# A graph attention and expert block on one core: one-hots on ScalarE, weights in PSUM, a three-part bfloat16 look-up

## The chip, the core and the metric

One core of a Trainium2 chip runs the kernel. TensorE (PE; its weight loads are shown apart as PEld), VectorE (DVE), ScalarE (ACT), GpSimd (POOL) and SyncE (SP, which issues DMAs) each work through their own instructions in order, and wait for each other through semaphores. The metric is the time of one execution on the device in microseconds. Three executions before the change took 2002.38, 2004.0 and 2011.26 us; the median is 2004.0.

## What is computed

A graph attention layer over 6250 nodes and 100000 edges (sorted by `dst`, arbitrary in `src`), and then an expert layer whose two experts are chosen once for all tokens. Cut to what matters here:

```python
h = (layernorm(x) @ W).reshape(N, 4, 64)               # N = 6250
h_l, h_r = (a_l * h).sum(-1), (a_r * h).sum(-1)
e = leaky_relu(h_l[row] + h_r[col], 0.2)               # 100000 edges x 4 heads; row = src, col = dst
m = segment_max(e, row)
ex = exp(e - m[row])
att = ex / segment_sum(ex, row)[row]
x = x + segment_sum(att[:, :, None] * h[col], row)     # the edge stage
...
x = x + expert_layer(layernorm(x))                     # 2 of 8 experts, 256 -> 512 -> 256, GELU
```

## The kernel before

**The stages.** First the edges are packed into keys and sorted on VectorE by source node, with transposes on TensorE, while TensorE and ScalarE make the table `h_table` in HBM: for each node its 256 values of h and four values h_r, 260 floats a row. The four h_l of a node stay in SBUF, in `hl` (node within a bin of 128 on the partitions, one bin after the other along the row). Then comes the edge stage, from about 294 to 1513 us, and then the normalisation, the routing and the expert layer.

**The edge stage.** The sorted edges stand in 832 tiles of 128 edges, and every tile belongs to one bin of 128 nodes. 32 tiles make a block (26 blocks, `BLOCKS`); a block is worked on in 8 steps of 4 tiles (`STEPS`, `PER`), and two steps are a batch of one-hots (`BATCH` = 8 tiles). `rows` holds two blocks (index `u`). While block k is summed, block n = k+1 is prepared; this interleaving, written out by hand, is the function `window` of each engine:

- GpSimd (`gather`, L412): for each tile one indirect DMA that fetches 128 rows of `h_table` into `rows[u]`. The gathers of block k+2 wait, eight at a time, for the sums of block k that free their place.
- ScalarE: `copy_ids` (L496) copies the block's ids of nodes, turned onto the free axis by `turn_ids` (L629). `place_targets` (L492) sets the indices of later gathers. For each step, `onehots_t` makes transposed one-hots by an Abs (L505) and a Relu (L507). `copy_looked_up` (L513) copies the values looked up to `hls`. `weights` (L517, L519) takes the exponentials: the weights of the edges, which it writes into a column of `rows`, and a row of factors.
- TensorE: `spread` (L641) repeats the ids of a step over the partitions, into one of the PSUM banks 2 and 3. `look_up` (L651) multiplies the transposed one-hots by `hl` in float32, which gives each edge the h_l of its source. `turn_hr` (L659) transposes the h_r that the gathers of block n brought, and so waits for all of them. `turn_ends`, `turn_carries` and `turn_highest` belong to the maximum over equal sources. `sum_step` (L687) multiplies the one-hots of block k by its weighted rows, into four PSUM banks in turn.
- VectorE: `one_hot` (L1017) makes the one-hots of a batch by one comparison of 128x1024. `weigh` (L1068) multiplies the rows of a step by their weights. `rescale` (L1077) adjusts the sum of a bin that goes on from the block before. `add_up` (L1084) adds each product from PSUM to the accumulator in SBUF. In between stand the scans for the maximum of each source: `steps_up`, `tile_ends`, `carries` (its first line is L1035), `segment_maxima`, `exponents`; `exponents` ends with the argument that `weights` waits for.

**The order in TensorE's window.** After `spread_factor` and `turn_ids`: the sums of step 0, spreads 0 and 1, and then for q = 1, 2, 3 the sums of step q, each followed by look-up 2q-2, spread 2q, look-up 2q-1, spread 2q+1. Then `turn_hr`, sums of step 4, look-ups 6 and 7, `turn_ends`, sums of step 5, `turn_carries`, sums of step 6, `turn_highest`, sums of step 7.

## Time and profile before

| | before |
|---|---|
| median of three executions | 2004.0 us (2002.38 to 2011.26) |
| profiled execution: its time, its span | 2003.56 us, 2001.5 us |
| TensorE busy (weight loads) | 1405.5 us, 70% (1038.8 us, 52%) |
| VectorE busy | 1395.9 us, 70% |
| ScalarE busy | 562.2 us, 28% |
| GpSimd busy | 946.7 us, 47% |
| mean granted TensorE clock | 0.805 of full speed |

The span goes from the first to the last instruction; the execution's own time has some 2 us more around it. A share of busy time is a mean over stages: GpSimd, for one, has nothing to do before 294 us and little after 1453. The edge stage is the longest, so it is read by itself, window by window, and in each window one asks which wait ends last. Rows of the timeline merge instructions of one line that follow each other (x4 means four of them), so that the duration of such a row includes the gaps between them.

### The profile page before, as it was taken

The page shows a single profiled execution, that of the slowest core. Times are in us where ns is not written, and L with a number is a line of the kernel's source. Part 1 is how long each engine was busy: PE and PEld are TensorE (multiplying, and loading weights), DVE is VectorE, ACT ScalarE, POOL GpSimd, SP SyncE. Part 2 cuts the span into 40 slices and gives each one's busy share as a digit, 9 for nine tenths or more (in the row PEclk, how much of TensorE's full clock was granted, in tenths as well). Part 3 has the DMA queues.
Part 4 walks back from the last instruction along what each step waited for, and adds up shares of the span by engine and source line. Part 5 has one row for each costly group of instructions (what it writes and reads, how often), then busy time and mean ns, then how long its engine had stood idle before and what let it go on. Part 6 is the DMA issues. An engine that isn't in the chain of part 4 may idle for free.

```text
span 2001.5 us, 26096 instructions
## 1 busy us (share of the span) xinstructions
PE 1405.5 (70%) x6292; PEld 1038.8 (52%) x6293; DVE 1395.9 (70%) x2993; ACT 562.2 (28%) x1144; POOL 946.7 (47%) x868
## 2 busy tenths in 40 slices
PE   0046654578787787777786878778861449999997
PEld 0034433456575565666565666656640126666665
DVE  8998883577787777778686787877767424455445
ACT  7723334222232322223232222223300012222221
POOL 0000017777777777777777777777705000000000
PEclk9997775677777877678787786777776669999999
DMA  5001113333333333333333333333714010000000
GB/s 160 0 19 40 40 38 90 99 98 98 97 93 99 97 98 96 97 97 93 99 95 95 99 96 99 94 96 96 88 14 128 0 47 11 21 21 15 17 21 23
DMA packets 71447, 141.38 MB, mean 71 GB/s; under 512 B 17032, under 2 KB 43974, under 8 KB 71366
## 3 DMA queue, kind: packets, MB, share of 16 engines
q0 software_dynamic: 39936, 110.81, 21.9%
q1 hardware_dynamic: 31430, 29.82, 4.6%
q14 instruction: 70, 0.57, 0.1%
q8 instruction: 11, 0.18, 0.0%
HBM read 127.51 MB, written 13.06 MB: 70 GB/s over the span
## 4 chain that ended last, share of the span: by engine, by line
issue 38%; POOL 37%; DVE 11%; PE 11%; DMA 1%; ACT 1%; DVEq 0%; POOLq 0%; ACTq 0%
POOL rows_x L412 36%; PE ps L687 4%; PE ps L599 4%; DVE arena_a L918 3%; DVE arena_a L919 3%; PE ps L651 1%; DMA rows_x<-h_table,idx 1%; DVE arena_a L879 1%; DVE arena_a L1084 1%; POOL arena_a L429 1%; PE ps L607 1%; ACT arena_b L484 1%; DVE arena_b L1017 0%; DVE rows_x L1068 0%; POOL r L433 0%
## 5 line engine op out<-in xcount | busy, mean ns | idle before, releaser
L412 POOL DMA_INDIRECT rows_x<-h_table,idx x832 | 905.8, 1089 | 545.3 <-issue 543.2
L687 PE MATMUL ps<-rows_x,arena_b 128*128 128x260 f32 x1664 | 598.8, 518 | 93.3 <-DVE rows_x L1068 48.3
L687 PEld LDWEIGHTS ps<-rows_x,arena_b 128*128 128x128 f32 x1664 | 391.4, 254 | 217.6 <-DVE arena_a L1084 78.6
L1084 DVE TENSOR_TENSOR arena_a<-arena_a,ps 128x260 f32 x832 | 351.0, 422 | 126.4 <-PE ps L687 38.9
L1068 DVE TENSOR_TENSOR rows_x<-rows_x 128x1024 f32<-128x1024 f32 x208 | 253.9, 1227 | 44.8 <-issue 34.0
L651 PEld LDWEIGHTS ps<-hl,arena_b 128*128 128x128 f32 x1664 | 238.6, 217 | 18.2 <-issue 9.9
L651 PE MATMUL ps<-hl,arena_b 128*128 x1664 | 231.9, 265 | 1.9 <-ACT arena_b L507 1.2
L433 POOL TENSOR_TENSOR r<-ve,half_col 128x4 f32<-128x4 f32 (+1 forms) x13 | 12.7, 978 | 439.7 <-DVE ve L1255 439.7
L505 ACT ACTIVATE arena_b<-ps,minus_n 128x512 f32<-128x512 f32 x208 | 141.1, 678 | 275.8 <-PE ps L641 275.8
L781 PE MATMUL ps<-arena_a,arena_b 128*128 128x512 f32 (+1 forms) x416 | 174.0, 576 | 1.3 <-ACT arena_a L563 1.2
L790 PE MATMUL ps<-arena_b,arena_a 128*128 128x256 f32 x784 | 172.7, 381 | 0.5 <-ACT arena_a L568 0.5
L790 PEld LDWEIGHTS ps<-arena_b,arena_a 128*128 128x128 f32 x784 | 147.9, 190 | 21.9 <-ACT arena_a L568 0.6
L507 ACT ACTIVATE arena_b<-arena_b,ones 128x512 f32<-128x512 f32 x208 | 150.2, 722 | 6.8
L568 ACT ACTIVATE arena_a<-ps,b_sb 128x512 f32<-128x512 f32 (+1 forms) x104 | 68.9, 663 | 257.9 <-PE ps L781 257.6
L1017 DVE TENSOR_TENSOR arena_b<-iota,slot_s 128x1024 f32<-128x1024 f32 x104 | 127.5, 1226 | 4.6 <-DVE arena_a L1077 4.3
L1250 DVE TENSOR_TENSOR arena_b<-ps,arena_a 128x256 f32<-128x256 f32 x49 | 20.8, 424 | 151.4 <-PE ps L790 151.4
L781 PEld LDWEIGHTS ps<-arena_a,arena_b 128*128 128x128 f32 x416 | 77.8, 192 | 90.6 <-issue 87.8
L659 PE MATMUL ps<-ident,rows_x 128*128 128x128 f32 x26 | 12.4, 476 | 132.2 <-DMA rows_x<-h_table,idx 132.2
L918 DVE TENSOR_TENSOR arena_a<-arena_a 128x512 f32<-128x512 f32 (+1 forms) x161 | 99.6, 619 | 5.9 <-DVE arena_a L919 1.1
L517 ACT ACTIVATE rows_x<-arg 128x128 f32<-128x128 f32 x26 | 11.2, 431 | 322.5 <-DVE arg L1061 322.5
L607 PE MATMUL ps<-ident,arena_a 128*128 128x128 f32 x120 | 22.7, 344 | 112.1 <-DVEq L937 112.1
L599 PE MATMUL ps<-wx,arena_b 128*128 128x264 f32 x200 | 79.1, 533 | 29.9 <-ACT arena_b L484 29.9
(238 smaller groups left out, 1316.6 us busy)
## 6 DMA issues: line engine op xcount, KB each, us to landing
rows_x<-h_table,idx POOLq DMA_INDIRECT x832
h_table<-arena_b SPq DMA_DIRECT2D x50, 130.0 KB, 1.9
rows_x<-in_x_dram SPq DMA_DIRECT2D x1, 6144.0 KB
out_dram<-arena_b SPq DMA_DIRECT2D x12, 512.0 KB, 2.9
rows_x<-in_x_dram SPq DMA_DIRECT2D x1, 4864.0 KB
arena_b<-in_L_ffn_W_dram SPq DMA_DIRECT2D x4, 512.0 KB, 5.4
rows_x<-in_x_dram SPq DMA_DIRECT2D x1, 1280.0 KB, 6.1
arena_a<-in_src_dram SPq DMA_DIRECT2D x1, 390.5 KB, 3.2
```

Source lines behind the costliest of these rows:

```text
L412: pool.indirect_dma_start(out=rows[:, u, t, :], out_offset=None, in_=h_table, in_offset=bass.IndirectOffsetOnAxis(ap=idx[:, u, t:t + 1], a ...
L505: act.activation(half, ps[:, 2 + w, :], ACT.Abs, scale=1.0 / STEEP, bias=minus_n[:, 0:1]).then_inc(s_abs, 1)
L507: act.activation(half, half, ACT.Relu, scale=-1.0, bias=ones[:, 0:1]).then_inc(s_oht, 1)
L599: last = pe.matmul(ps[:, 6 + u, 0:HW + H], xh_t[:, u, k, :], wx[:, k, :], start=(k == 0), stop=(k == KD - 1))
L651: last = pe.matmul(ps[:, 1, t * H:(t + 1) * H], onehot_t[:, j % 2, t % PER, :], hl[:, ds(b, 1), :].rearrange("p o h -> p (o h)"), start=Tr ...
L687: pe.matmul(ps[:, 4 + t % 4, 0:HW], onehot[:, q // 2 % 2, t % BATCH, :], rows[:, u, t, :], start=True, stop=True).then_inc(s_sum, 1)
L781: last = pe.matmul(ps[:, 2 + f % 2, 0:n * P], w1_sb[:, f // 4, k, f % 4 * P:(f % 4 + 1) * P], u_t[:, k, 0:n * P], start=(k == 0), stop=(k ...
L790: last = pe.matmul(ps[:, 4 + b, 0:D], act_t[:, u, f, b * P:(b + 1) * P], w2_sb[:, f // 4, f % 4, :], start=(f == 0), stop=(f == 7))
L918: own.add(dve.tensor_tensor(to_lo, lo, hi, ALU.min))
L1017: dve.tensor_tensor(onehot[:, w, :, :], iota_1[:, :].rearrange("p (o n) -> p o n", o=1).to_broadcast([P, BATCH, P]), at, ALU.is_equal).the ...
L1068: dve.tensor_tensor(v[:, :, :, 0:FH], v[:, :, :, 0:FH], v[:, :, :, FH:FW].to_broadcast([P, PER, H, FH]), ALU.mult).then_inc(s_msg, 1)
L1084: dve.tensor_tensor(where, where, ps[:, 4 + t % 4, 0:HW], ALU.add).then_inc(s_add, 1)
```

## The change

- `one_hot` moves from VectorE to ScalarE: for each of a batch's eight tiles an Abs of (node number - id), 128x128, then two Relu(1 - x) of 128x512, each of which releases the sums of one step. ScalarE's window is written anew around it: a batch after the copy of the ids, one ahead of steps 4 and 5 of the transposed one-hots, one ahead of the copy of the looked-up values, and one after it. Each waits until the sums have freed its place.
- `weights` writes the exponentials twice: into bank 3 of PSUM, which `weigh` on VectorE now reads, and into `rows` as before (for the sum of weights).
- `hl` is split once into three bfloat16 parts that add up to it exactly (`hl_parts`, five VectorE operations ahead of the keys' unpacking). `look_up` multiplies bfloat16 one-hots by the 12 columns of these parts, `copy_looked_up` copies 384 instead of 128 columns, and `sum_looked_up`, new on VectorE ahead of `carries`, adds the three parts.
- Bank 3 now holds the weights, so there is one bank for `spread`. TensorE's window has sums in halves of two tiles, with one look-up and one spread behind each half; look-up j stands ahead of spread j+1.

```diff
-        (onehot, onehot_t) = carve(arena_b, [(F32, [2, BATCH, P]), (F32, [2, PER, P])])
+        (onehot, onehot_t, hls, score, score_m, arg) = carve(arena_b, [
+            (F32, [2, BATCH, P]), (BF16, [2, PER, P])] + [(F32, [T, H])] * 4)
...
-                act.activation(half, ps[:, 2 + w, :], ACT.Abs, scale=1.0 / STEEP, bias=minus_n[:, 0:1]).then_inc(s_abs, 1)
+                act.activation(half, ps[:, SPREAD, :], ACT.Abs, scale=1.0 / STEEP, bias=minus_n[:, 0:1]).then_inc(s_abs, 1)
                 act.wait_ge(s_abs, n * STEPS + j + 1)
                 act.activation(half, half, ACT.Relu, scale=-1.0, bias=ones[:, 0:1]).then_inc(s_oht, 1)
+
+            def one_hot(batch, w):
+
+                for t in range(BATCH):
+                    act.activation(onehot[:, w, t, :], iota_1[:, :], ACT.Abs, scale=-1.0, bias=slot_s[:, ds(batch * BATCH + t, 1)]).then_inc(s_near, 1)
+                for k in range(2):
+                    act.wait_ge(s_near, (batch + 1) * BATCH - (1 - k) * PER)
+                    half = onehot[:, w, k * PER:(k + 1) * PER, :].rearrange("p t n -> p (t n)")
+                    act.activation(half, half, ACT.Relu, scale=-1.0, bias=ones[:, 0:1]).then_inc(s_onehot, 1)
...
             def weights(n, u):
                 act.wait_ge(s_arg, n + 1)
+                act.activation(ps[:, WEIGHTS, 0:P], arg[:, :, :].rearrange("p t h -> p (t h)"), ACT.Exp).then_inc(s_wgt, 1)
                 act.activation(rows_hf[:, u, :, :, FH], arg[:, :, :], ACT.Exp).then_inc(s_wgt, 1)
...
+            def window(k, u, gathered):
+
+                n = k + 1
+                for q in range(STEPS):
+                    if q == 0 and gathered is not None:
+                        act.wait_ge(s_gat[u], gathered * 16 * T)
+                        place_targets(n + 1, u)
+                    if q == 0:
+                        copy_ids(n, 1 - u)
+                    if q % 2 == 0:
+                        if q or gathered is not None:
+                            act.wait_ge(s_sum, k * T + q * PER)
+                        one_hot(k * (STEPS // 2) + q // 2 + 1, (q // 2 + 1) % 2)
+                    if q < 4:
+                        onehots_t(n, 2 * q)
+                        onehots_t(n, 2 * q + 1)
+                    if q == 4:
+                        copy_looked_up(n)
                 weights(n, 1 - u)
...
             def look_up(n, j, at_start=False):
...
-                    last = pe.matmul(ps[:, 1, t * H:(t + 1) * H], onehot_t[:, j % 2, t % PER, :],
-                                     hl[:, ds(b, 1), :].rearrange("p o h -> p (o h)"), start=True, stop=True, skip_group_check=True)
+                    last = pe.matmul(ps[:, 1, t * 3 * H:(t + 1) * 3 * H], onehot_t[:, j % 2, t % PER, :],
+                                     hl_parts[:, ds(b, 1), :, :].rearrange("p o s h -> p (o s h)"), start=True, stop=True, skip_group_check=True)
...
+                for q in range(4):
+                    sum_step(k, u, q, (0, PER // 2))
+                    if q:
+                        look_up(n, 2 * q - 1)
+                    spread(n, 1 - u, 2 * q)
+                    sum_step(k, u, q, (PER // 2, PER))
+                    look_up(n, 2 * q)
+                    spread(n, 1 - u, 2 * q + 1)
                 turn_hr(n, 1 - u, gathered)
...
+            def sum_looked_up(n):
+                dve.wait_ge(s_hls, n + 1)
+                dve.tensor_reduce(hls[:, :, :], hls_parts[:, :, :, :].rearrange("p t s h -> p t h s"), X, ALU.add).then_inc(s_hlsum, 1)
...
                 v = rows[:, u, q * PER:(q + 1) * PER, :].rearrange("p t (h f) -> p t h f", h=H)
-                dve.tensor_tensor(v[:, :, :, 0:FH], v[:, :, :, 0:FH], v[:, :, :, FH:FW].to_broadcast([P, PER, H, FH]), ALU.mult).then_inc(s_msg, 1)
+                w = ps[:, WEIGHTS, q * PER * H:(q + 1) * PER * H].rearrange("p (t h o) -> p t h o", h=H, o=1)
+                dve.tensor_tensor(v[:, :, :, 0:FH], v[:, :, :, 0:FH], w.to_broadcast([P, PER, H, FH]), ALU.mult).then_inc(s_msg, 1)
```

How the change moves instructions, at two places of a window. On TensorE, from the first spread of a window on (`ids_t` to `ps` is a spread, `rows_x` to `ps` a sum, `hl` or `hl_parts` to `ps` a look-up), before:

```order
L641 MATMUL ps<-ids_t,ident_b 128x128 [waits s_abs]
L641 MATMUL ps<-ids_t,ident_b 128x128 x3
L641 MATMUL ps<-ids_t,ident_b 128x128 [waits s_abs]
L641 MATMUL ps<-ids_t,ident_b 128x128 x3
L686 REGISTER_ALU [waits s_msg,s_onehot]
L687 MATMUL ps<-rows_x,arena_b 128x260 [waits s_add]
L686 REGISTER_ALU
L687 MATMUL ps<-rows_x,arena_b 128x260 [waits s_add]
L686 REGISTER_ALU
L687 MATMUL ps<-rows_x,arena_b 128x260 [waits s_add] x2
```

and after the change:

```order
L670 MATMUL ps<-ids_t,ident_b 128x128 [waits s_abs]
L670 MATMUL ps<-ids_t,ident_b 128x128 x3
L716 REGISTER_ALU
L717 MATMUL ps<-rows_x,arena_b 128x260 [waits s_add] x2
L328 REGISTER_ALU
L328 TENSOR_LOAD bins_row
L676 REGISTER_ALU
L680 ISA [waits s_hls,s_oht]
L680 MATMUL ps<-hl_parts,arena_b 128x12
```

Two spreads followed each other, with four sums ahead of the first look-up; now a look-up, which waits for ScalarE's Relu (`s_oht`), stands two sums behind the only spread that was issued.

On ScalarE, from one step of the transposed one-hots to the next (`arena_b` from `ps,minus_n` is their Abs, from `arena_b,ones` a Relu, from `iota,slot_s` the new Abs of a one-hot), steps 3 and 4 before:

```order
L505 ACTIVATE arena_b<-ps,minus_n 128x512 [waits s_look,s_spread]
L507 ACTIVATE arena_b<-arena_b,ones 128x512 [waits s_abs]
L502 REGISTER_ALU
L505 ACTIVATE arena_b<-ps,minus_n 128x512 [waits s_look,s_spread]
L507 ACTIVATE arena_b<-arena_b,ones 128x512 [waits s_abs]
```

and behind step 3 after the change:

```order
L509 ACTIVATE arena_b<-ps,minus_n 128x512 [waits s_look,s_spread]
L511 ACTIVATE arena_b<-arena_b,ones 128x512 [waits s_abs]
L560 REGISTER_ALU
L516 ISA [waits s_sum]
L516 ACTIVATE arena_b<-iota,slot_s 128x128
L516 ISA
L516 ACTIVATE arena_b<-iota,slot_s 128x128
```

Step 4 followed step 3 at once; now the eight Abs and two Relu of a one-hot batch stand between them.

## Rows read from the trace of the kernel before

**Rows 1.** The page's costliest groups: operation, count | busy us, mean ns | idle before

```profile
L412 POOL DMA_INDIRECT rows_x<-h_table,idx x832 | 905.8, 1089 | 545.3 <-issue 543.2
...
L1084 DVE TENSOR_TENSOR arena_a<-arena_a,ps 128x260 f32 x832 | 351.0, 422 | 126.4 <-PE ps L687 38.9
```

**Rows 2.** Of line L517: duration ns min/median/max, first and last start us

```profile
L517 ACT ACTIVATE rows_x<-arg x26: 427/431/437, 354.8 to 1477.8; 128x128 f32<-128x128 f32 x26
```

**Rows 3.** Timeline, 858 to 870 us: start us, us, engine, line, operation, [idle before]

```profile
858.33 1.23 DVE L1017 TENSOR_TENSOR arena_b<-iota,slot_s 128x1024 f32<-128x1024 f32 x1 [0.18 <-DVE arena_a L1077]
858.41 1.96 POOL L412 DMA_INDIRECT rows_x<-h_table,idx  x1 [0.30 <-issue]
...
868.21 2.12 DVE L1084 TENSOR_TENSOR arena_a<-arena_a,ps 128x260 f32 x4 [0.23 <-DVE step_up L1022]
...
869.10 0.95 POOL L412 DMA_INDIRECT rows_x<-h_table,idx  x1 [0.30 <-issue]
```

**Rows 4.** Timeline, first half of the window from 852.83 us

```profile
852.83 0.43 ACT L517 ACTIVATE rows_x<-arg 128x128 f32<-128x128 f32 x1 [11.82 <-DVE arg L1061]
...
853.91 0.28 ACT L496 ACTIVATE ids_t<-ps 128x128 bf16<-128x128 bf16 x1 [0.65 <-PE ps L629]
854.08 0.22 ACT L492 ACTIVATE idx<-slot_d 128x32 uint32 x1
...
856.27 3.83 PE L687 MATMUL ps<-rows_x,arena_b 128*128 128x260 f32 x8 [2.40 <-DVE rows_x L1068]
...
860.64 0.69 ACT L505 ACTIVATE arena_b<-ps,minus_n 128x512 f32<-128x512 f32 x1 [6.33 <-PE ps L641]
...
861.36 0.72 ACT L507 ACTIVATE arena_b<-arena_b,ones 128x512 f32<-128x512 f32 x1
...
864.23 0.38 PE L641 MATMUL ps<-ids_t,ident_b 128*128 128x128 bf16 x4
...
864.65 0.69 ACT L505 ACTIVATE arena_b<-ps,minus_n 128x512 f32<-128x512 f32 x1 [1.24 <-PE ps L641]
...
865.53 1.97 PE L687 MATMUL ps<-rows_x,arena_b 128*128 128x260 f32 x8
...
873.16 0.38 PE L641 MATMUL ps<-ids_t,ident_b 128*128 128x128 bf16 x4
```

**Rows 5.** Timeline, second half of that window and the next L517

```profile
877.62 0.49 PE L659 MATMUL ps<-ident,rows_x 128*128 128x128 f32 x1 [4.08 <-DMA rows_x<-h_table,idx]
...
881.53 3.42 PE L651 MATMUL ps<-hl,arena_b 128*128 x16
...
885.43 0.28 DVE L1035 COPY end_row<-ps 1x128 f32<-1x128 f32 x1 [1.73 <-PE ps L664]
...
891.69 1.22 DVE L1017 TENSOR_TENSOR arena_b<-iota,slot_s 128x1024 f32<-128x1024 f32 x1
...
897.08 0.43 ACT L517 ACTIVATE rows_x<-arg 128x128 f32<-128x128 f32 x1 [11.82 <-DVE arg L1061]
```

**Rows 6.** Timeline, second half of the last window that looks ahead

```profile
1460.34 0.50 PE L659 MATMUL ps<-ident,rows_x 128*128 128x128 f32 x1 [10.69 <-DMA rows_x<-h_table,idx]
...
1465.80 0.28 DVE L1035 COPY end_row<-ps 1x128 f32<-1x128 f32 x1
```

**Rows 7.** Timeline, the first look-up of the kernel

```profile
312.03 0.72 ACT L507 ACTIVATE arena_b<-arena_b,ones 128x512 f32<-128x512 f32 x1
...
312.90 0.37 PE L651 MATMUL ps<-hl,arena_b 128*128 x1 [1.20 <-ACT arena_b L507]
```

**Rows 8.** Timeline, where the table ends and the keys are unpacked

```profile
290.89 0.17 ACT L489 ACTIVATE hl<-ps 128x4 f32 x1
...
291.48 1.02 DVE L996 TENSOR_SCALAR arena_b<-ps 128x832 int32<-128x832 int32 x1 [1.69 <-PE ps L607]
```

**Rows 9.** Stretches of 2 us: length, busy us by engine, granted clock (PEclk), DMA

```profile
858.00:860.00 2.00, 2.00 (x7) 1.33 (x7) 1.71 (x3) 0.00 (x0) 1.70 (x2) 0.50 0.29 83
866.00:868.00 2.00, 2.00 (x14) 1.80 (x12) 1.98 (x3) 1.39 (x3) 1.39 (x3) 1.00 0.33 98
```

93 lines of the change are left out of this document (45 added, 48 removed).

## The prediction

> **What bounds the kernel now.** I read the costliest groups first, then the waits around the gathers, then one window of the edge stage in order of time. The weights of an edge block (32 tiles of 128 edges) are ready when ScalarE's exponential at L517 starts; the 26 rows of that line run from 354.8 to 1477.8 us [rows 2], so 25 windows take 1123.0 us, 44.92 us each. That is 56% of the span, and the change sits in it.
>
> GpSimd is the engine that never rests there. Its 832 gathers take 1089 ns on average, 905.8 us, and nearly all its idle time is its own issue, no wait for another engine [rows 1]. An undisturbed gather takes 0.95 us and has 0.30 us of issue before it [rows 3], 1.25 us in all, so a block of 32 costs 40.0 us. What is lost to lengthened gathers is 832 x (1.089 - 0.95) = 116 us. The rows show what lengthens them: the gather at 858.41 starts while VectorE makes a one-hot (L1017, both inputs in SBUF, 1.23 us) and takes 1.96 us, while the one at 869.10 starts inside VectorE's additions of L1084, which read one input from PSUM, and takes 0.95 us [rows 3].
>
> The other engines meet the gathers once a window, at the transpose of L659. In the window from 852.83 TensorE ends its last spread product at 873.16 + 0.38 = 873.54 [rows 4] and then stands idle 4.08 us until the gather lands at 877.62 [rows 5]. So the window has two halves: 20.7 us from L517 to the end of the spreads, and 877.62 to 897.08, 19.5 us, from the transpose to the next L517 [rows 4, 5]. Without the gather they would take 40.2 us. The gather holds the loop, but only by about 4 us; whatever frees the gather meets the second limit at once.
>
> **The gathers, freed.** Per window the change takes four one-hots off VectorE and gives the eight weighings an operand in PSUM. If an operand in PSUM leaves gathers alone, as at 869.10, a block of gathers falls from 44.9 to about 40.4 us (40.0, and 0.4 allowed for the short VectorE operations between SBUF tiles that stay). The weighing itself should cost what it costs now: with one input in PSUM, L1084 takes 422 ns for 260 elements [rows 1], and 764 more at 1.05 ns each (the 1.23 us of the 1024-wide L1017 [rows 3] less that 0.42) make 1.23 again. The Trainium skill (GPSIMD Engine Reference, 1. Specifications) says that GpSimd shares its SBUF interfaces with VectorE and contends with operations that have two SBUF inputs; the rows of these two gathers agree, and by that rule alone the edge stage would lose the whole 4.5 us a window.
>
> **First half of a window, as the new order makes it.** Before, two spread banks let ScalarE work on step j+1 while TensorE looked up step j. Now there is one bank, and spread j+1 stands behind look-up j on TensorE, which waits for ScalarE's Relu of step j. Each of the eight steps becomes one closed exchange:
> - Abs to Relu 861.36 - 860.64 = 0.72, and Relu 0.72: 1.44 us [rows 4].
> - From the end of Relu (312.03 + 0.72) to the first look-up product at 312.90: 0.15 us [rows 7].
> - Four look-up products. A bfloat16 product with 12 columns isn't in the trace. Its bounds are the four spread products, 0.38 us, and half of the sixteen float32 products of a late look-up pair at the low clock, 1.71 us [rows 4, 5]. It is nearest to the spread, which also loads bfloat16 weights for each tile; I take 0.5, and a little more at the low clock.
> - Spread of the next step to its Abs: 864.23 to 864.65, 0.42 us [rows 4], about 0.6 at the low clock.
>
> That is 2.5 us at 2.4 GHz and 2.75 at 1.2; both clocks are granted within a window (0.50 at 858 us, 1.00 at 866) [rows 9]. I take 2.63. The two sums that TensorE does in each exchange (half of 1.97 us, or of 3.83 at the low clock [rows 4]) hide behind ScalarE's 1.44 us, barely so at the low clock.
>
> The one-hots are now eight Abs of 128x128 and two Relu of 128x512 on ScalarE. Neither operation has a row of this width from SBUF with a bias column. Two small ScalarE operations start as little as 0.17 us apart (853.91 and 854.08); a 128x128 exponential from SBUF takes 0.43 [rows 4]. Back-to-back operations overlap, so I take 0.30 between these ends: 8 x 0.30 + 2 x 0.72 = 3.85 us a batch, between 2.8 and 4.9. The Trainium skill (ScalarE: Activation LUTs, What ACT_TABLE_LOAD costs) gives 280 ns + 0.833 ns an element with a bias column and 93 ns of overlap, which would make an estimated 3.8 us; its rules for kernel authors send relu to VectorE, which speaks against this move, since a batch costs VectorE 1.23 us.
>
> Where do the four batches lie? The first of a window, behind the copy of the ids, would run from about 1.6 to 5.4 us after L517. Products start 3.44 us after L517 (856.27) [rows 4]; two tiles at 0.96 and a spread of 0.55 let the first Abs start at 6.0, so this batch is hidden by 0.6 us. The second stands between Relu of step 3 and Abs of step 4, with nothing on TensorE to cover it but two sums: it is wholly on the path. The third follows Relu of step 7 and delays the copy of the looked-up values. The fourth starts after the sums of step 5 and ends before the next exponential is due.
>
> Sum: 6.0 + 3 x 2.63 + 1.44 + 3.85 + 3 x 2.63 = 27.1 us from L517 to the last spread, against 20.7. The first half grows by 6.4 us. That VectorE has two one-hots less there doesn't help, since it no longer sets the pace.
>
> **Second half.** Before, the transposed ends and the carries had to wait for two float32 look-ups, 3.42 us at the low clock [rows 5], and the carries (L1035) started 885.43 - 877.62 = 7.8 us after the transpose; in the last window that looks ahead, at a higher clock, 1465.80 - 1460.34 = 5.5 us [rows 6]. Now one bfloat16 look-up stands there. But the copy waits for ScalarE's third batch: 1.44 + 3.85 = 5.3, the copy of 384 columns 0.5 (between 0.28 for 128 [rows 4] and 0.72 for 512), then VectorE's new reduction of 384 to 128, 0.55 (between 0.28 for the 128-wide L1035 and 1.23 for 1024 [rows 3, 5]): carries at 6.4 at the earliest, and 7.2 at the low clock, where VectorE's own additions and weighing end later. So 0.6 us is gained at the low clock and 0.9 lost at the high one. The one-hot of L1017 on VectorE's path (891.69, 1.22 us [rows 5]) is gone. The half becomes 19.5 - 0.6 - 1.2 = 17.7, or 1477.8 - 1460.34 = 17.4 [rows 2, 6] plus 0.9 less 1.2 = 17.1. I take 17.3.
>
> Window: 27.1 + 17.3 = **44.4 us**. This is above the 40.4 of the freed gathers, so the gathers now wait for sums, and TensorE and ScalarE, taking turns, hold the loop.
>
> **Outside the loop.** Five new VectorE operations split hl into three parts ahead of the sorted keys. They wait for ScalarE's last copy (290.89 + 0.17 = 291.06), and the keys started at 291.48 [rows 8]; five of about 0.28 with a link between them end near 293.2: +1.7 us on the first gather (1.2 to 2.5). In the first window the gathers still lead: 0 to 5 us more, I take 3. In the last window three one-hots leave VectorE, which bounds it: -3.6 us. The table of the exponential and what comes after the edge stage stay as they are.
>
> Against the profiled execution's own time, 2003.6 us (span 2001.5; the median of the runs is 2004.0): 2003.6 + 1.7 + 3 + 25 x (44.4 - 44.92) - 3.6 = 2003.6 + 1.7 + 3 - 13 - 3.6 = **1992 us**. Against the median, 0.5% is 10 us, about what can be told from no change.
>
> **Rivals.**
> - *Gathers bind again.* If the exchange takes 2.4 us and Abs comes every 0.17, the window falls to about 24 + 16.5 = 40.7, and the gathers' 40.4 decide: 2003.6 + 1.7 - 25 x 4.5 - 3.6 = 1889 us. For it: the lower bounds. Against it: every one of them must hold.
> - *The clock stays high.* TensorE no longer idles 4 us for the gather; with exchanges of 2.5, first Abs at 5.6 and a second half of 16.9 the window is 5.6 + 15.0 + 1.44 + 3.85 + 16.9 = 42.8: 2003.6 + 1.7 + 3 - 53 - 3.6 = 1952 us. Against it: the second batch leaves TensorE idle over 3 us, and after 2.40 us of idling at 856.27 the clock was 0.50 [rows 4, 9].
> - *Slower: ScalarE's second batch and the low clock.* If the idle time behind that batch keeps the clock at 1.2 GHz to the window's end, exchanges take 2.8 and the second half 17.8: 6.0 + 16.8 + 1.44 + 3.85 + 17.8 = 45.9, or 2004.7 + 25 x (45.9 - 44.92) = 2029 us, where 2004.7 is 2003.6 and the terms outside the loop; with Abs every 0.43 us, 1.0 more in the first half and 0.8 in the second, 47.7, or 2074 us. It decides from a window of 44.9.
> - *The PSUM operand doesn't spare the gathers.* Then a block of gathers stays near 44 us, level with the exchange, and the time is within a few us of the forecast; only the gathers' rows would show it.
>
> **Chances.** Window of 43.7 to 45.1 us, 1974 to 2010 us: 0.40, of which half lies under 1994. High clock or a cheap exchange, 1905 to 1974: 0.22. Gathers bind, below 1905: 0.06. Slower, a window above 45.1: 0.32, of which 0.02 is still within 0.5%. So faster by over 0.5% 0.20 + 0.22 + 0.06 = 0.48, within 0.5% 0.22, slower 0.30. The range leaves out the gather floor and a tenth at the upper end: 1930 to 2050. Since both signs have weight, the forecast's own range is 1974 to 2010.
>
> **What would show it.** Right: gathers with a mean near 0.96 us and idle time that ends with TensorE's sums; the transpose of L659 no longer waiting for a DMA; Abs of the exchange starting every 2.5 to 2.8 us, with one gap of 3.9 us more in the middle; 25 windows of about 44. Wrong: exchanges under 2.4 or over 3.0 us, batches outside 2.8 to 4.9, gathers still lengthened inside the weighing, or a transpose that still waits for its gather.

## Result, and the profile of the changed kernel

The changed kernel takes 1938.75 us (median, 1936.21 to 1941.02), the kernel before 2003.88 (2002.38 to 2011.26) on the same chip: 0.966 times as long, interval [0.9645, 0.9683]. That is 65 us less. The forecast was 1992 us, 12 less; the measured time lies inside the range given (1930 to 2050) but below the forecast's own one (1974 to 2010).

The spans of the two profiled executions differ by 66.4 us (2001.5 and 1935.1). The exponential that makes the weights of a block (L517 before, L531 now) cuts the span in pieces:

| stretch | before | after | difference | predicted |
|---|---|---|---|---|
| start to the first exponential | 354.8 | 358.8 | +4.0 | +1.7 |
| 25 windows | 1123.0 | 1057.9 | -65.1 | -10 (+3 and -13) |
| last exponential to the last addition | 34.5 | 30.8 | -3.7 | -3.6 |
| from there to the end | 489.2 | 487.5 | -1.7 | 0 |

So the windows hold the difference. The row of L531 that answers to [rows 2] gives the second line: 1416.7 - 358.8 = 1057.9 us. The first of these windows takes 49.8 us, since the gathers lead there, and the other 24 take 42.00 on average (before 53.6 and 44.56). The two rows below are this one and the transpose that meets the gathers (L688, before L659) with what TensorE stood idle for ahead of it; columns are line, engine, operation, count: shortest, median and longest ns, first and last start:

```profile
L531 ACT ACTIVATE rows_x<-arena_b x26: 411/413/415, 358.8 to 1416.7; 128x128 f32<-128x128 f32 x26
```

```profile
L688 PE MATMUL ps<-ident,rows_x x26: 334/343/498, 350.8 to 1400.3; 128*128 128x128 f32 x26
its engine sat idle before it (us, times) until:
  DMA rows_x<-h_table,idx: 52.7, 6
```

The weight load and the product of one transpose each count, so these are 3 transposes of 26: that of the start, that of the first window, and 0.19 us in the last.

The last window stands apart, and a mean over 24 hides it: it took 48.3 us before and 41.5 after, where the 23 in the middle took 44.40 and 42.02. In both kernels the gathers of the last block land late: in mid-loop a transpose that waits starts 1.9 us after GpSimd's last gather of its block, the last one 6.9 us after it before the change and 12.0 now. In the changed kernel the DMA engines are full from 1388 to 1398 us (share 1.02, at 82 GB/s; in mid-loop 0.40 at 97, further down). The kernel before stood idle 10.69 us ahead of its last transpose [rows 6]; the changed one comes to it later in its window and loses 0.19. So of the 65 us the first window gives 3.7, the 23 in the middle 55 and the last 6.8. Why the DMA is slow there no run shows. The stretch (length, busy us of PE, PEld, DVE, ACT and POOL, granted clock, DMA share, GB/s), and the transpose (start us, us, engine, line, operation, [idle before]):

```profile
1388.20:1398.00 9.80, 7.08 (x35) 4.89 (x34) 3.80 (x8) 7.33 (x17) 0.04 (x1) 0.56 1.02 82
...
1400.27 0.39 PE L688 MATMUL ps<-ident,rows_x 128*128 128x128 f32 x1 [0.19 <-DMA rows_x<-h_table,idx]
```

The costliest groups of the page, which answer to [rows 1] (count | busy us, mean ns | idle before):

```profile
L416 POOL DMA_INDIRECT rows_x<-h_table,idx x832 | 799.0, 960 | 586.9 <-issue 538.9
...
L1122 DVE TENSOR_TENSOR arena_a<-arena_a,ps 128x260 f32 x832 | 350.8, 422 | 288.8 <-PE ps L717 218.9
...
L1106 DVE TENSOR_TENSOR rows_x<-rows_x,ps 128x1024 f32<-128x1024 f32 x208 | 251.4, 1219 | 12.0 <-ACT rows_x L531 0.7
L516 ACT ACTIVATE arena_b<-iota,slot_s 128x128 f32<-128x128 f32 x832 | 253.5, 387 | 11.5 <-PE ps L717 11.5
...
L680 PE MATMUL ps<-hl_parts,arena_b 128*128 x832 | 115.1, 184 | 140.4 <-ACT arena_b L511 140.3
...
L520 ACT ACTIVATE arena_b<-arena_b,ones 128x512 f32<-128x512 f32 x208 | 137.1, 706 | 0.0
```

A gather takes 0.960 us in place of 1.089, and VectorE's additions (L1122), which waited 38.9 us for TensorE's sums before [rows 1], now wait 218.9 us for them. The weighing (L1106) costs 1.22 us with its operand in PSUM as it did without. TensorE's look-ups (L680) wait for ScalarE's Relu (L511).

One window shows why. It starts with L531 at 870.77. ScalarE's rows in the middle of it:

```profile
881.46 0.69 ACT L509 ACTIVATE arena_b<-ps,minus_n 128x512 bf16<-128x512 f32 x1 [0.97 <-PE ps L670]
882.18 0.72 ACT L511 ACTIVATE arena_b<-arena_b,ones 128x512 bf16<-128x512 bf16 x1
883.87 0.69 ACT L509 ACTIVATE arena_b<-ps,minus_n 128x512 bf16<-128x512 f32 x1 [0.97 <-PE ps L670]
884.59 0.72 ACT L511 ACTIVATE arena_b<-arena_b,ones 128x512 bf16<-128x512 bf16 x1
885.22 2.43 ACT L516 ACTIVATE arena_b<-iota,slot_s 128x128 f32<-128x128 f32 x8
887.55 1.32 ACT L520 ACTIVATE arena_b<-arena_b,ones 128x512 f32<-128x512 f32 x2
888.78 0.67 ACT L509 ACTIVATE arena_b<-ps,minus_n 128x512 bf16<-128x512 f32 x1
```

Abs (L509) comes every 2.41 us and waits 0.97 each time for the spread: the closed exchange that the prediction describes. In mid-window the second batch of one-hots (L516, L520) stands between Relu and the next Abs, which comes 4.91 us after the last. TensorE's side of an exchange at the high clock, its look-up behind the batch, and an exchange at the low clock with ScalarE's next Abs; behind them the two stretches by engine:

```profile
880.63 0.55 PE L680 MATMUL ps<-hl_parts,arena_b 128*128 x4 [0.59 <-ACT arena_b L511]
881.04 0.38 PE L670 MATMUL ps<-ids_t,ident_b 128*128 128x128 bf16 x4
...
890.34 0.55 PE L680 MATMUL ps<-hl_parts,arena_b 128*128 x4 [3.16 <-ACT arena_b L511]
...
977.34 0.55 PE L680 MATMUL ps<-hl_parts,arena_b 128*128 x4
977.74 0.59 PE L670 MATMUL ps<-ids_t,ident_b 128*128 128x128 bf16 x4
...
978.37 0.69 ACT L509 ACTIVATE arena_b<-ps,minus_n 128x512 bf16<-128x512 f32 x1 [1.18 <-PE ps L670]
```

```profile
879.00:881.50 2.50, 1.91 (x14) 1.37 (x14) 1.76 (x3) 1.45 (x3) 1.89 (x3) 1.00 0.40 97
...
976.00:978.00 2.00, 2.00 (x11) 1.29 (x10) 0.64 (x2) 1.16 (x2) 1.39 (x3) 0.50 0.28 85
```

The four look-ups reach the spread in 0.41 us at 2.4 GHz and 0.40 at 1.2; only the spread is slower, 0.42 to the next Abs against 0.63 here. Over all windows, 48 exchanges wholly at the high clock take 2.41 us on average and 41 wholly at the low one 2.62.

### The profile page after: what moved, and what is told of

It reads as the page before. It is cut to its first block, busy times and chain, and to the rows that moved or that the text cites. A ratio compares the mean times of both kernels' runs of the same rounds, so it can differ in the third digit from the quotient of the medians.

```text
span 1935.1 us, 26266 instructions
## 1 busy us (share of the span) xinstructions
PE 1287.7 (67%) x5460; PEld 866.8 (45%) x5461; DVE 1288.5 (67%) x2920; ACT 950.3 (49%) x2210; POOL 839.9 (43%) x868
## 3 DMA queue, kind: packets, MB, share of 16 engines
q0 software_dynamic: 39936, 110.81, 22.6%
## 4 chain that ended last, share of the span: by engine, by line
issue 33%; PE 23%; DVE 19%; ACT 18%; POOL 4%; DVEq 2%; ACTq 1%; DMA 0%; POOLq 0%
PE ps L717 10%; ACT arena_b L516 5%; ACT arena_b L509 5%; DVE arena_a L1122 4%; PE ps L629 4%; ACT arena_b L511 4%; PE ps L680 4%; DVE arena_a L947 3%; PE ps L670 3%; DVE arena_a L948 3%; POOL rows_x L416 2%; ACT arena_b L520 2%; DVE rows_x L1106 1%; DVE arena_a L908 1%; POOL arena_a L433 1%
## 5 line engine op out<-in xcount | busy, mean ns | idle before, releaser
L416 POOL DMA_INDIRECT rows_x<-h_table,idx x832 | 799.0, 960 | 586.9 <-issue 538.9
L1122 DVE TENSOR_TENSOR arena_a<-arena_a,ps 128x260 f32 x832 | 350.8, 422 | 288.8 <-PE ps L717 218.9
L717 PEld LDWEIGHTS ps<-rows_x,arena_b 128*128 128x128 f32 x1664 | 369.0, 244 | 153.1 <-issue 62.2
L1106 DVE TENSOR_TENSOR rows_x<-rows_x,ps 128x1024 f32<-128x1024 f32 x208 | 251.4, 1219 | 12.0 <-ACT rows_x L531 0.7
L516 ACT ACTIVATE arena_b<-iota,slot_s 128x128 f32<-128x128 f32 x832 | 253.5, 387 | 11.5 <-PE ps L717 11.5
L509 ACT ACTIVATE arena_b<-ps,minus_n 128x512 bf16<-128x512 f32 x208 | 142.2, 684 | 171.2 <-PE ps L670 171.2
L680 PE MATMUL ps<-hl_parts,arena_b 128*128 x832 | 115.1, 184 | 140.4 <-ACT arena_b L511 140.3
L680 PEld LDWEIGHTS ps<-hl_parts,arena_b 128*128 128x128 bf16 x832 | 82.1, 99 | 248.5 <-issue 231.8
L511 ACT ACTIVATE arena_b<-arena_b,ones 128x512 bf16<-128x512 bf16 x208 | 150.0, 721 | 6.7
L520 ACT ACTIVATE arena_b<-arena_b,ones 128x512 f32<-128x512 f32 x208 | 137.1, 706 | 0.0
L670 PE MATMUL ps<-ids_t,ident_b 128*128 128x128 bf16 x832 | 100.8, 259 | 9.1 <-ACT ids_t L500 8.3
```

The costliest lines, as they stand in the source:

```text
L416: pool.indirect_dma_start(out=rows[:, u, t, :], out_offset=None, in_=h_table, in_offset=bass.IndirectOffsetOnAxis(ap=idx[:, u, t:t + 1], a ...
L509: act.activation(half, ps[:, SPREAD, :], ACT.Abs, scale=1.0 / STEEP, bias=minus_n[:, 0:1]).then_inc(s_abs, 1)
L511: act.activation(half, half, ACT.Relu, scale=-1.0, bias=ones[:, 0:1]).then_inc(s_oht, 1)
L516: act.activation(onehot[:, w, t, :], iota_1[:, :], ACT.Abs, scale=-1.0, bias=slot_s[:, ds(batch * BATCH + t, 1)]).then_inc(s_near, 1)
L520: act.activation(half, half, ACT.Relu, scale=-1.0, bias=ones[:, 0:1]).then_inc(s_onehot, 1)
L680: last = pe.matmul(ps[:, 1, t * 3 * H:(t + 1) * 3 * H], onehot_t[:, j % 2, t % PER, :], hl_parts[:, ds(b, 1), :, :].rearrange("p o s h -> ...
```

## Experiments

Each was timed beside runs of the kernel before on the same chip, which stood at 2000 to 2006 us. The changed kernel wasn't timed again beside them, so a difference from its 1938.75 us can hold a few us that come of the chip. Theory A: the closed exchange holds the loop of the changed kernel and the gathers have room. Its rivals: VectorE's relief made the gain (B), the gathers still hold the loop (C).

**One-hots back on VectorE.** The call goes from ScalarE's window to VectorE's, behind the rescaling.

```diff
-                        one_hot(k * (STEPS // 2) + q // 2 + 1, (q // 2 + 1) % 2)
...
+                dve.tensor_tensor(onehot[:, w, :, :], iota_1[:, :].rearrange("p (o n) -> p o n", o=1).to_broadcast([P, BATCH, P]), at,
+                                  ALU.is_equal).then_inc(s_onehot, 2)
...
+                        one_hot(k * (STEPS // 2) + q // 2 + 1, (q // 2 + 1) % 2)
```

> The changed kernel with its one-hots back on VectorE (one operation of 1.23 us for eight tiles, four a window), everything else as changed. Theory A, the closed exchange of TensorE and ScalarE holds the loop and the second batch of one-hots is on its path: the gap of 4.9 us between two Abs in mid-window shrinks to an exchange of 2.5, the first half falls from 25.1 to about 22.7 us; the second half gains one or two one-hots on VectorE, 16.9 + 1.2 to 2.4 = 18.1 to 19.3; sum 40.8 to 42.0. The four one-hots lengthen gathers again by 4 of the 12 operations that did before, 4/12 x 4.5 = 1.5 us, a block of 41.5: window 41.5 to 42.0, time 1925 to 1940 us, about the same as changed, with a gather mean near 1.00 us. Theory B, the gain came from VectorE being relieved of 4.9 us a window: window 44 to 46, time 1990 to 2035 us.

Measured 1959.3 us, ratio 0.976 [0.9727, 0.9798], windows of 42.89, between the two theories. The gap in mid-window was gone (2.43 us), as A has it. But the gathers were lengthened more than A allowed, to a mean of 1.033 us, and the transpose waited for its gather again, in 18 of the 23 middle windows. So taking this part back loses 20 of the 65 us. VectorE has its 4.9 us of one-hots a window back, and the second half is 1.5 us longer (18.3); but the first is rid of the batch, and the middle windows less their waits for gathers (0.77 us on average) take 41.75, no more than the changed kernel's 42.02. So what the windows lost is the gathers' room, and B falls. Outside them VectorE's relief shows: behind the last exponential 34.7 us pass in place of 30.8.

**The weighing from SBUF.**

```diff
-                w = ps[:, WEIGHTS, q * PER * H:(q + 1) * PER * H].rearrange("p (t h o) -> p t h o", h=H, o=1)
-                dve.tensor_tensor(v[:, :, :, 0:FH], v[:, :, :, 0:FH], w.to_broadcast([P, PER, H, FH]), ALU.mult).then_inc(s_msg, 1)
+                dve.tensor_tensor(v[:, :, :, 0:FH], v[:, :, :, 0:FH], v[:, :, :, FH:FW].to_broadcast([P, PER, H, FH]), ALU.mult).then_inc(s_msg, 1)
```

> The changed kernel with the eight weighings reading their weights from SBUF again. Theory A: 8 of the 12 operations that lengthened gathers before come back, 8/12 x 4.5 = 3.0 us a window, gather mean 1.05 us, a block of 43.0, which passes the 42.0 of the exchange: window 43, time about 1939 + 24 x 1 = 1963 us (1950 to 1985). The transpose of the rows waits for its gather again. Theory C, the one-hots alone lengthened gathers and the operand in PSUM does nothing for them: gather mean stays at 0.96, window 42.0, time 1939 us.

Measured 1984.0 us, ratio 0.990 [0.986, 0.9931]; windows of 44.13 and gathers of 1.070. Theory A's upper end: without the operand in PSUM 45 of the 65 us are lost, and C, by which the gathers would have stayed at 0.96, falls. The rows of the gathers in these two runs:

```profile
L416 POOL DMA_INDIRECT rows_x<-h_table,idx x832 | 859.3, 1033 | 547.0 <-issue 538.5 <-PE ps L699 8.5
```

```profile
L416 POOL DMA_INDIRECT rows_x<-h_table,idx x832 | 890.2, 1070 | 543.5 <-issue 534.1 <-PE ps L717 9.4
```

The waits for TensorE's sums, 48.0 us in the changed kernel, are down to 8.5 and 9.4: in both runs GpSimd is again the engine that never rests.

**Half of the gathers left out, before and after.** From the third block on, each kernel gathers every second tile only, and the waits count half; the tiles left out keep old rows.

```diff
                 for t in range(g * GROUP, (g + 1) * GROUP):
+                    if t % every:
+                        continue
                     pool.indirect_dma_start(out=rows[:, u, t, :], out_offset=None, in_=h_table,
...
-                        gather(i * 2 + u + 2, u, g, i + 2)
+                        gather(i * 2 + u + 2, u, g, i + 2, every=2)
```

> The kernel before with the gathers of every second tile left out from the third block on (the tiles keep old rows, so the output is not the reference's). What the rest of a window takes without the gathers is then seen alone. By the prediction's reading 20.7 + 19.5 = 40.2 us: 2004 - 25 x 4.7 = 1886 us (1875 to 1900). By the run that kept weights in PSUM alone, whose gathers were no longer late and whose windows took 43.8: 1970 to 1980 us.

> The changed kernel with the same gathers left out (output not the reference's). Theory A, the exchange of TensorE and ScalarE holds its windows: they stay at 42.0 us; only the few windows that catch up behind the first lose up to 2 us: 1930 to 1940 us. Theory C, gathers still hold the loop: 41 us or less a window, below 1915 us.

The changed kernel stayed where it was: 1940.9 us, 24 windows of 42.06 where it had 42.00. The kernel before fell to 1931.7 us, windows of 41.68, neither the 40.2 of the prediction nor the 43.8 of the run with the weights in PSUM alone (below). So the gathers held the loop before, by 2.6 us in each middle window (44.40 to 41.79) and 9.3 in the last (48.3 to 39.0), 2.9 on average, and they don't hold it after. What both kernels take without these gathers is nearly the same, 41.7 and 42.1: the change gives what freed gathers are worth to the kernel before (72 us by this run), and the rest of the window gained nothing. The rows of the exponential, before and after the change, without half the gathers:

```profile
L519 ACT ACTIVATE rows_x<-arg x26: 427/432/437, 351.5 to 1405.1; 128x128 f32<-128x128 f32 x26
...
L533 ACT ACTIVATE rows_x<-arena_b x26: 411/413/421, 358.7 to 1418.1; 128x128 f32<-128x128 f32 x26
```

The kernel before, freed, doesn't run evenly: its first half takes from 20.0 to 31.1 us with the granted clock of that half (between 0.92 and 0.53, correlation -0.94 over 23 windows). TensorE's rows of the same work in two windows, and the two stretches by engine (columns as above):

```profile
635.77 1.71 PE L653 MATMUL ps<-hl,arena_b 128*128 x8
...
639.77 3.78 PE L689 MATMUL ps<-rows_x,arena_b 128*128 128x260 f32 x8
...
676.30 0.95 PE L653 MATMUL ps<-hl,arena_b 128*128 x8
...
678.42 2.07 PE L689 MATMUL ps<-rows_x,arena_b 128*128 128x260 f32 x8
```

```profile
628.00:642.00 14.00, 14.00 (x62) 12.69 (x62) 7.75 (x14) 5.64 (x8) 4.78 (x4) 0.50 0.16 38
671.00:682.00 11.00, 11.00 (x87) 9.77 (x86) 9.11 (x16) 7.44 (x12) 4.59 (x5) 1.00 0.18 51
```

With float32 look-ups and the spreads ahead, TensorE has no pause in that half, so the half takes what the clock makes of it. After the change the first half varies only from 24.4 to 25.8 us.

**Float32 look-ups in the changed kernel.**

```diff
-                    last = pe.matmul(ps[:, 1, t * 3 * H:(t + 1) * 3 * H], onehot_t[:, j % 2, t % PER, :],
-                                     hl_parts[:, ds(b, 1), :, :].rearrange("p o s h -> p (o s h)"), start=True, stop=True, skip_group_check=True)
+                    last = pe.matmul(ps[:, 1, t * H:(t + 1) * H], onehot_t[:, j % 2, t % PER, :],
+                                     hl[:, ds(b, 1), :].rearrange("p o h -> p (o h)"), start=True, stop=True, skip_group_check=True)
```

> The changed kernel with the look-ups as float32 products of hl again (12 columns back to 4, the transposed one-hots in float32); the two other thirds of the sum stay zero, so VectorE's reduction and the copy keep their place. Theory A: the look-up of the closed exchange, 0.40 us as four bfloat16 products, becomes 0.86 to 1.7 us as float32, so each of the six exchanges of the first half and the one of mid-window grows by 0.46 to 1.3 us, 3.2 to 9 us a window: 1939 + 24 x 3.2 to 9 = 2015 to 2155 us, so that the whole change without this part would be slower than before. Theory B, the products are hidden behind ScalarE or the gathers: 1935 to 1950 us.

Measured 2160.6 us, ratio 1.079 [1.0759, 1.081]: even a little above what A gave. 222 us are lost against the changed kernel, windows of 51.2. The clock is granted at 0.50 for most of the first half (0.59 on average), and an exchange there is 3.92 us. TensorE's rows of one, and its stretch by engine:

```profile
943.19 1.85 PE L682 MATMUL ps<-hl,arena_b 128*128 x8
944.90 0.59 PE L672 MATMUL ps<-ids_t,ident_b 128*128 128x128 bf16 x4
945.28 2.05 PE L719 MATMUL ps<-rows_x,arena_b 128*128 128x260 f32 x4
```

```profile
945.00:950.00 5.00, 5.00 (x24) 4.20 (x23) 2.41 (x5) 1.96 (x3) 1.56 (x2) 0.50 0.06 11
```

The closed chain gives this length, 1.44 for Abs and Relu, 0.15, 1.71 and 0.62; and look-ups, spread and sums fill it too, 5.00 of 5.00 us busy. Which of the two sets the pace isn't separated. Giving up the second spread bank is affordable only with the bfloat16 look-ups: 1.71 us from look-up to spread here, 0.40 there.

**The second batch in the pauses of the exchange.** `near` makes the Abs of the tiles named, `cut` one Relu of four tiles; the call of `one_hot` ahead of step 4 is gone.

```diff
+                    if q == 2:
+                        act.wait_ge(s_sum, k * T + q * PER)
+                        near(batch, 0, range(0, 3))
+                        onehots_t(n, 4)
+                        near(batch, 0, range(3, 6))
+                        onehots_t(n, 5)
+                        near(batch, 0, range(6, 8))
+                        onehots_t(n, 6)
+                        cut(batch, 0, 0)
+                        onehots_t(n, 7)
+                        cut(batch, 0, 1)
```

> The changed kernel with the window's second batch of one-hots cut up and laid into the pauses of about 0.97 us that ScalarE has between a Relu and the next Abs (3, 3 and 2 of the eight Abs, then the two Relu). Theory A: the gap of 4.9 us becomes an exchange of 2.5 to 2.7, the first half falls from 25.1 to 22.8 us, the window would be 39.7 and is caught by the gathers at 40.0 to 40.4: time 1939 - 24 x 1.6 to 2.0 = 1890 to 1901 us. Theory B, VectorE or the granted clock holds the window: it stays near 42, time 1930 to 1940 us.

Measured 1901.6 us, ratio 0.948 [0.9441, 0.9511], windows of 40.56; A's upper end, and 37 us less than the changed kernel. The batch now lies where ScalarE used to wait:

```profile
870.31 0.69 ACT L509 ACTIVATE arena_b<-ps,minus_n 128x512 bf16<-128x512 f32 x1
871.03 0.72 ACT L511 ACTIVATE arena_b<-arena_b,ones 128x512 bf16<-128x512 bf16 x1
871.65 0.97 ACT L515 ACTIVATE arena_b<-iota,slot_s 128x128 f32<-128x128 f32 x3
872.72 0.69 ACT L509 ACTIVATE arena_b<-ps,minus_n 128x512 bf16<-128x512 f32 x1
```

Three Abs between a Relu and the next Abs, and the exchange still takes 2.41 us. GpSimd waits only 7.3 us for sums in the whole run, so the gathers stand level with the rest: a block of them takes 40.2 us, and so does a middle window (40.18). No transpose of a middle window waits for its gather; the last one does, and its window takes 49.45:

```profile
L537 ACT ACTIVATE rows_x<-arena_b x26: 411/412/415, 362.4 to 1385.8; 128x128 f32<-128x128 f32 x26
...
1368.86 0.50 PE L706 MATMUL ps<-ident,rows_x 128*128 128x128 f32 x1 [9.63 <-DMA rows_x<-h_table,idx]
```

**The same with half of the gathers left out.** The edit just shown and that of the left-out gathers together.

> The kernel with the second batch in the pauses, with the gathers of every second tile left out from the third block on (output not the reference's). If the gathers held it at 40.6 us a window, the rest is seen: 42.0 - 2.4 = 39.6 us, and the time 1902 - 24 x 1.0 = 1878 us (1868 to 1888). If the exchange still held it, 1895 to 1905 us.

Measured 1891.5 us (1882.8 to 1896.2), between the two; its windows take 39.99 us against 40.56. Most of this lies in the last window, 39.9 against 49.45; the middle ones take 40.00 against 40.18, so there little more is to be had. The first half is 22.6 us and the second 17.4. Against the changed kernel without half its gathers (42.06) the moved batch is worth 2.1 us a window: 2.7 in the first half, less 0.6 by which the second grew.

```profile
L539 ACT ACTIVATE rows_x<-arena_b x26: 411/412/415, 351.0 to 1360.6; 128x128 f32<-128x128 f32 x26
```

**Two spread banks in the changed kernel.** The bank for it comes from the sums, and spread j+2 stands behind look-up j, as before.

```diff
-        SPREAD, WEIGHTS = 2, 3
+        WEIGHTS = 7
...
-                    last = pe.matmul(ps[:, SPREAD, at:at + P], ident_b[:, t * H:t * H + 1].to_broadcast([P, P]), ids_t[:, u, :],
+                    last = pe.matmul(ps[:, 2 + j % 2, at:at + P], ident_b[:, t * H:t * H + 1].to_broadcast([P, P]), ids_t[:, u, :],
...
-                    pe.matmul(ps[:, 4 + t % 4, 0:HW], onehot[:, q // 2 % 2, t % BATCH, :], rows[:, u, t, :],
+                    pe.matmul(ps[:, 4 + t % 3, 0:HW], onehot[:, q // 2 % 2, t % BATCH, :], rows[:, u, t, :],
```

> The changed kernel with two spread banks again, TensorE's spreads in the order of before, and the weights in a bank taken from the sums, which rotate through three. Theory A, the single bank closes the exchange and the exchange holds the window: ScalarE works on one step while TensorE looks up the other, a pair of steps takes about 4.0 us instead of 5.0, and the first half falls by at least 3 us to 22 or less; the gathers at 40.1 to 40.6 then decide: 1895 to 1910 us. Rival: three banks for the sums cost the first half what the two spread banks give (in the run of the weights alone, with three banks, the first Abs came 10.1 us after the exponential, 2.7 later than before): 1930 to 1950 us.

Measured 1900.8 us, ratio 0.950 [0.9465, 0.953], windows of 40.49: theory A. The exchange opens; behind the second batch ScalarE alone sets the pace, an Abs every 1.33 us:

```profile
862.94 0.67 ACT L509 ACTIVATE arena_b<-ps,minus_n 128x512 bf16<-128x512 f32 x1
863.64 0.72 ACT L511 ACTIVATE arena_b<-arena_b,ones 128x512 bf16<-128x512 bf16 x1
864.27 0.67 ACT L509 ACTIVATE arena_b<-ps,minus_n 128x512 bf16<-128x512 f32 x1
```

Here the transpose waits for its gather in each of the middle windows, 2.1 us on average: the gathers hold them, at 40.07 us.

**Weights in PSUM alone, in the kernel before.** Bank 7 for the weights, sums in three banks as above, nothing else changed.

```diff
+                act.activation(ps[:, WEIGHTS, 0:P], arg[:, :, :].rearrange("p t h -> p (t h)"), ACT.Exp).then_inc(s_wgt, 1)
                 act.activation(rows_hf[:, u, :, :, FH], arg[:, :, :], ACT.Exp).then_inc(s_wgt, 1)
```

> The kernel before with one part of the change alone: weights kept in a PSUM bank for the weighing. The bank comes from the sums, which rotate through three banks in place of four; both spread banks, VectorE's one-hots and the float32 look-ups stay. Theory A: gathers are lengthened by the four one-hots only, a block of 41.5 to 42, above the 40.2 of the rest: time 2004 - 25 x 2.9 to 3.4 = 1919 to 1931 us, so this part alone is worth as much as the whole change. Theory B, VectorE's work sets the window: within 10 us of 2004. Theory C, one-hots alone lengthen gathers: gather mean stays at 1.09, about 2004 us.

Measured 1987.8 us, ratio 0.990 [0.9848, 0.995]: outside all three. Gathers fell to 1.021 us, so the operand in PSUM spares them here too and C falls. But the windows took 43.7, above the 41.7 of the kernel before without half its gathers, and the gathers were no longer late. Whether losing the fourth sum bank or the clock costs those 2 us was not taken apart: the first Abs came 10.1 us after the exponential, 7.4 before. So this run doesn't show what freed gathers alone are worth; the kernel before with half of them left out does, 72 us.

**The copy ahead of the third batch.**

```diff
+                    if q == 4:
+                        copy_looked_up(n)
                     if q % 2 == 0:
...
-                    if q == 4:
-                        copy_looked_up(n)
```

> The changed kernel with ScalarE's copy of the looked-up values ahead of the window's third batch of one-hots instead of behind it. Theory P, that of the prediction: the copy waits for the batch and the carries for the copy, so the second half loses 1.5 to 2.2 us and the time 24 times that, limited by the gathers at 40.1: 1893 to 1903 us. Theory V: VectorE is busy up to the reduction anyhow (its weighing ends 0.1 us before the copy), so the second half stays at 16.8 us and the time at 1935 to 1940 us.

Measured 1927.9 us, ratio 0.962 [0.9592, 0.9645], between the two theories. The windows decide: 41.84 us against 42.00, a second half of 16.68 against 16.85, which is 4 us in all. The profiled execution's span is 9.1 us shorter than the changed kernel's, and 4.7 of that lie ahead of the first exponential, which this edit doesn't touch. So theory V, but for these 4 us. ScalarE's and VectorE's rows of the changed kernel say the same:

```profile
899.90 1.32 ACT L520 ACTIVATE arena_b<-arena_b,ones 128x512 f32<-128x512 f32 x2
901.13 0.47 ACT L526 ACTIVATE hls_parts<-ps 128x384 f32<-128x384 f32 x1
...
900.29 1.22 DVE L1106 TENSOR_TENSOR rows_x<-rows_x,ps 128x1024 f32<-128x1024 f32 x1
901.63 0.59 DVE L1086 TENSOR_REDUCE arena_b<-hls_parts 128x128 f32<-128x384 f32 x1
902.13 0.27 DVE L1068 COPY end_row<-ps 1x128 f32<-1x128 f32 x1
```

The weighing ends at 901.51, the copy at 901.60: the reduction was due anyhow.

**Batch in the pauses, copy ahead, and the parts of hl behind the gather's addresses.** The two edits that lay the batch into the pauses and put the copy ahead, and the block of L1021 to L1029 moved:

```diff
             dve.sem_inc(s_target, 1)
+            dve.wait_ge(s_hcopy, 2 * BINS)
+            rest_a, rest_b = tmp_a[:, 0:BINS, 0:H], tmp_b[:, 0:BINS, 0:H]
+            dve.tensor_copy(hl_parts[:, :, 0, :], hl[:, :, :]).then_inc(s_parts, 1)
...
```

> The changed kernel with the second batch in the pauses of the exchange, the copy of the looked-up values ahead of the third batch, and the three parts of hl made behind the gather's addresses instead of ahead of them. If gathers hold the loop now (40.1 of 40.6 us a window), the copy gives nothing and the parts 1.2 us: 1890 to 1904 us, within 0.5% of the run with the batch alone (1902). If the rest of the window still holds it, the copy gives 0.2 us a window more: 1893 to 1897, which this run can't tell from the first.

Measured 1894.3 us (1893.35 to 1894.64), ratio 0.946 [0.9426, 0.9486], windows of 40.58, where both theories have it. The second half fell to 16.88 us, from 17.45 with the batch alone, but the transpose waits for its gather in 12 of the 23 middle windows again: the gathers take it back. This is the fastest version that gathers every row, but its interval overlaps those of the batch in the pauses alone and of two spread banks, and its windows are as long; its first exponential is at 349.7 us, which is mostly the start-up's own spread (last section).

## Why the prediction was right or wrong

**Right, the mechanism.** Gathers of 0.96 us were foretold and came; they wait for sums, the transpose stopped waiting for its gather after the first window, the exchange of TensorE and ScalarE became the bound, and the second batch lies wholly on its path. Leaving out gathers and moving the batch show both. The weighing from PSUM cost what it did; the stretch behind the last exponential fell by 3.7 us where 3.6 was worked out.

**Wrong, the size of the window: 44.4 foretold, 42.0 measured.** The step that failed is the sum of the window's terms: every one was taken too long, the first half by 2.0 us in all and the second by 0.45. Since 44.4 was to stand just under 44.92, this error of 5% took nearly the whole gain out of the forecast. The terms, averaged over 23 windows:

| term | predicted | measured |
|---|---|---|
| exponential to first Abs | 6.0 | 5.45 |
| six exchanges | 15.8 (2.63 each) | 15.0 (2.50 each) |
| from Abs 3 to Abs 4, with the second batch | 5.29 | 4.91 |
| last Abs to the transpose | 0 | -0.2 |
| first half | 27.1 | 25.15 |
| second half | 17.3 | 16.85 |

- *The first Abs.* Its 6.0 was worked out at the low clock, and there it is 5.86; where the high clock is granted from the exponential on, it is 4.85.
- *The exchange.* Abs, Relu and the step to the look-up were right (1.44 and 0.15). The look-up was taken at 0.5 us "and a little more at the low clock", from the row nearest to it; it measured 0.40 at both clocks. The spread's step was right at either clock (0.42 and 0.62). So 2.41 and 2.62 in place of 2.5 and 2.75.
- *The batch.* I took 0.30 for each Abs, which was right (0.29), but 0.72 for each of two Relu that don't wait for each other; they follow the last at 0.61, and the Relu ahead of the batch ends under its first Abs. From first one-hot Abs to the next Abs it is 3.56 us, not 3.85. The Trainium skill (ScalarE: Activation LUTs, What ACT_TABLE_LOAD costs) gives 280 ns + 0.833 ns an element with a bias column, 387 and 706 ns for these two shapes, and an overlap of 93 ns; 8 x 0.294 + 2 x 0.613 = 3.58 us is an estimate by that page, and the trace agrees: 387, 706 and 3.56. In the prediction the page's figures were summed to 3.8, and the rows' larger sum was kept.
- *The second half.* The copy did wait for the third batch, but VectorE sets the carries' time: moving the copy gave 0.17 us, not the 2 that the working would give. With its one-hot gone VectorE ends that half at 16.85 (16.4 to 16.9, at a granted clock of 0.80 to 0.90).
- *The first window* takes 7.8 us more than the others, 3 was foretold.

**The windows averaged.** 44.92 was worked out as a mean that held the first window, 53.6 us, and the last, 48.3. Those in the middle took 44.40, so 44.4 was a forecast of no change for them. The total isn't touched by this, but the 10 us forecast lay all in the first window (6.2) and the last (3.9), where 3.7 and 6.8 came, and the 55 us of the middle ones were not foreseen. The idle time of 10.69 us in the last window [rows 6] was read and put in no term.

**"It holds the loop, but only by about 4 us."** One window was read, with the low clock in one part and the high one in another, and 40.2 us came out. Without half its gathers the kernel before takes 41.7 on average, because its float32 products make TensorE the bound of the first half whenever the clock is low. The gathers held the loop by 2.9 us. This number was in no term of the sum, but it made the new first half look worse than it was: it was to grow by 6.4 us from 20.7, and grew by 1.2 from the 24.0 that it takes without these gathers.

**The rivals.** "The clock stays high" gave 1952 us and a window of 42.8, nearest to what came, and its reason holds for one half: in the second the clock was granted at 0.83, where it was 0.70 before and the half's length went with it (17.0 to 19.5 us, correlation -0.94 over 24 windows). In the first it was 0.80, where it was 0.83 before. There what spoke against this rival came: TensorE stands idle 3.16 us over the second batch, and the exchange from Abs 5 to Abs 6 ran at 0.50 to 0.53 in each of the 24 windows behind the first (0.96 on average with the batch in the pauses). The exchange loses little by the low clock, 0.21 us. "Gathers bind again" didn't come about in the changed kernel, and does with two spread banks (middle windows of 40.07, foretold 40.4); with the batch in the pauses gathers and exchange stand level. Its own sum, 24 + 16.5, is 40.5 and not 40.7. The slower rival, an exchange of 2.8 us at a lasting low clock, didn't come; with float32 look-ups it does, at 3.92. "The PSUM operand doesn't spare the gathers" falls with the two runs that take it away and put it in alone.

**Outside the loop** the parts of hl cost 1.2 us and not 1.7: the keys start 297.01 - 295.23 = 1.78 us after the last copy of the table, where it was 0.59 [rows 8].

```profile
295.23 0.17 ACT L493 ACTIVATE hl<-ps 128x4 f32 x1
...
297.01 1.02 DVE L1034 TENSOR_SCALAR arena_b<-ps 128x832 int32<-128x832 int32 x1
```

## What to carry to other kernels

Where a resource is only a little ahead of the next, freeing it is worth the small difference, so size the next bound by a run with the first one taken out, and not from one window. When a forecast is a small difference of two large sums, the sum's error decides its sign: here 0.1 us in an exchange that comes six times a window moved the answer by 15 us. And where two engines take turns through one buffer, look for work that fits into the pauses of the one before giving it a place of its own: laid between the steps, the same batch cost the exchange nothing (2.41 us), and the window was 2.1 us shorter. A mean over windows can also hide one that is unlike the others: in the three fastest versions here that gather every row the last window is 9 to 11 us longer than those before it, for gathers that land late.

## What the runs showed of the hardware that was not expected

- Four bfloat16 look-ups of 12 columns take 0.40 us to the next spread at 1.2 GHz and 0.41 at 2.4; four float32 ones of 4 columns take 1.71 and 0.91.
- A fully busy TensorE was seen at either level: 14.00 of 14.00 us at 0.50 and 11.00 of 11.00 at 1.00 in the same kernel, rows above.
- An operation of VectorE with both inputs in SBUF lengthens gathers, and the prices don't add up: one-hots (127 us busy) and weighings (251 us) alone cost the gathers 61 and 92 us, both together 107. The Trainium skill (GPSIMD Engine Reference, 1. Specifications) names two SBUF inputs as a case of contention with VectorE; the runs agree.
- The stage ahead of the edges is the same code in all kernels up to the sorted keys, yet the first exponential came between 349.7 and 362.4 us over thirteen profiled executions. The changed kernel's and the earlier one's table loops run alike up to 126 us and part at the matmuls from 131 us on; the clock granted from 140 to 180 us was 0.66 in the one and 0.74 in the other, from 180 to 220 us 0.90 and 0.71. Differences of up to 10 us between single executions of two kernels here say nothing of the edit.
